# Out rows in the space of x and adjacency, a deeper ring of rows, and another order on VectorE

**Trace summary.** How to read it: one execution, slowest core, us unless ns; L and a number is a source line. 1 busy time by engine, 2 the same in 40 slices (tenths; PEclk the granted TensorE clock), 3 DMA queues, 4 the chain that set the end, 5 groups by cost and what they waited for, 6 DMA issues and landing times.

```text
span 482.8 us, 12975 instructions
## 1 busy us (share of the span) xinstructions
PE 446.9 (93%) x3750; PEld 423.1 (88%) x3750; DVE 372.9 (77%) x1541; ACT 361.1 (75%) x981; POOL 301.7 (62%) x303
## 2 busy tenths in 40 slices
PE   4999999999999896875999999999999999999994
PEld 3878888888888786875999999999999999999994
DVE  3599999999999988847876777777777677777761
ACT  3777787887787776762777788787887887878863
POOL 0564777777776756677655665656656555666564
PEclk9999999999999998995999999999999999999998
DMA  7954766775554312222222222222222222222110
GB/s 228 311 120 138 229 209 185 210 227 166 165 155 139 98 41 79 72 83 73 79 68 78 67 65 72 79 76 67 75 66 73 76 72 77 64 67 75 56 42 5
DMA packets 66901, 52.22 MB, mean 108 GB/s; under 512 B 10680, under 2 KB 62530, under 8 KB 66832
## 3 DMA queue, kind: packets, MB, share of 16 engines
q1 hardware_dynamic: 56736, 34.19, 25.7%
q0 software_dynamic: 9088, 17.07, 9.8%
q10 hardware_dynamic: 1008, 0.14, 0.2%
HBM read 30.53 MB, written 22.66 MB: 110 GB/s over the span
## 4 chain that ended last, share of the span: by engine, by line
PE 61%; DVE 29%; issue 4%; POOL 2%; DMA 1%; ACT 1%; DVEq 1%; POOLq 0%; ACTq 0%
PE bank L1310 26%; PE bank L1296 17%; DVE row L707 6%; PE bank L1291 5%; PE bank L1272 3%; DVE pr L677 3%; PE bank L1214 3%; DVE st L684 3%; DVE st L715 2%; PE bank L1195 2%; POOL rows_by_group L479 1%; PE bank L1250 1%; DVE row L722 1%; DVE onehot L851 1%; PE bank L1222 1%
## 5 line engine op out<-in xcount | busy, mean ns | idle before, releaser
L488 POOL DMA_INDIRECT out_rows<-ob,out_ids x156 | 160.2, 1027 | 103.3 <-DVE ob L1043 54.5
L583 ACT ACTIVATE gT<-bank,wbuf 128x256 f32<-128x256 f32 (+1 forms) x368 | 132.5, 443 | 56.1 <-PE bank L1296 39.5
L479 POOL DMA_INDIRECT rows_by_group<-row,pos x128 | 126.0, 984 | 57.4 <-issue 39.6
L1310 PE MATMUL bank<-wbuf,gT 128*128 128x128 f32 x1248 | 155.9, 276 | 0.4 <-ACT gT L583 0.4
L1310 PEld LDWEIGHTS bank<-wbuf,gT 128*128 128x128 f32 x1248 | 148.6, 193 | 0.6 <-ACT gT L583 0.6
L1296 PE MATMUL bank<-xsT,w1buf 128*128 128x256 f32 x768 | 107.4, 289 | 0.0
L1043 DVE TENSOR_TENSOR ob<-bank,xb 128x256 f32<-128x256 f32 (+1 forms) x92 | 35.3, 384 | 79.1 <-PE bank L1310 69.7
L1296 PEld LDWEIGHTS bank<-xsT,w1buf 128*128 128x128 f32 x768 | 95.9, 190 | 0.2
L518 ACT ACTIVATE gz<-xin,bias,rstd 128x128 f32<-128x128 f32 x128 | 52.4, 481 | 0.0
L1009 DVE SCALAR_TENSOR_TENSOR xb<-rows,b_pair 128x128 f32<-128x128 f32 x156 | 48.3, 342 | 0.0
L994 DVE TENSOR_SCALAR xs<-rows 128x128 f32<-128x128 f32 x156 | 48.3, 356 | 0.0
(11 more groups left out here) (147 smaller groups left out, 657.6 us busy)
## 6 DMA issues: line engine op xcount, KB each, us to landing
rows<-rows_by_group SPq DMA_DIRECT2D x64, 132.0 KB
xin<-in_x SPq DMA_DIRECT2D x32, 256.0 KB, 3.8
ain<-in_adj SPq DMA_DIRECT2D x32, 256.0 KB, 4.2
rows_by_group<-pad_rows SPq DMA_DIRECT2D x14, 264.0 KB, 4.6
out_rows<-ob,out_ids POOLq DMA_INDIRECT x156
rows_by_group<-row,pos POOLq DMA_INDIRECT x128, 3.1
rows<-rows_by_group SPq DMA_DIRECT2D x28, 66.0 KB
experts<-in_L_ffn_W SPq DMA_DIRECT2D x1, 1024.0 KB, 7.6
```

What stands on the lines that cost most here:

```text
L479: pool.indirect_dma_start(rows_dram, bass.IndirectOffsetOnAxis(ap=pos[:, pair % 4, g:g + 1], axis=0), row[:, r, b, E:E + ROW], None).then_ ...
L488: pool.indirect_dma_start(out, bass.IndirectOffsetOnAxis(ap=out_ids[:, c % (2 * BUFS), j:j + 1], axis=0), ob[:, m, j], None, bounds_check= ...
L583: last = act.activation(gT[:, t, s, h, 0:size], ps_h[t][s][:, h, 0:size], ACT.Gelu, bias=wbuf[:, m, s, PACK - HT + h:PACK - HT + h + 1])
L1310: last = pe.matmul(ps_y[t][:, j], gT[:, t, s, h, j * P:(j + 1) * P], wbuf[:, m, s, HID + h * P:HID + (h + 1) * P], start=s + h == 0, stop= ...
```

**Starting point.**

- median of 3 runs: 485.24 us (484.22 to 485.25)
- profiled execution: 484.72 us, span 482.8 us
- mean granted TensorE clock: 0.982
- TensorE busy: 446.9 us (93%)
- VectorE busy: 372.9 us (77%)
- ScalarE busy: 361.1 us (75%)
- GpSimd busy: 301.7 us (62%)

**Reference program.**

```python
x = x + gnn(layernorm(x), adj)       # gnn: h = LN(x); x + relu((adj @ h) @ W_rel + b_rel + h @ W_root)
xn = layernorm(x)
idx = top_k(xn @ Wg + bg, 2)
h = gelu(xn @ W1[e] + b1[e])         # HID = 256, exact gelu
out = x + xn + sum over the 2 experts e of (h @ W2[e] + b2[e])
```

**Patch.** Out rows get 16 buffers, which lie where `xin` and `ain` lay; rows get 8 buffers, out ids 20. In VectorE's loop over chunks, the norm of chunk c and the low part of chunk c-1 come first, then `finish`, the first weights, and the out ids and `xb` of chunk c-2. Around the start of the second stage VectorE's work, some of ScalarE's and some of TensorE's rank work is put in another order; the table's steps are spread otherwise, and the last of them falls to chunk 12 at the latest (`DROPS`).

```diff
-DROPS = 11
-FREE7 = 15
+DROPS = 12
+FREE7 = 16
 BUFS = 4
+ROWBUFS = 8
+OUTBUFS = 16
+IDBUFS = OUTBUFS + BUFS
...
-        xin = sb("xin", [P, LOADS, UB, P])
-        ain = sb("ain", [P, LOADS, UB, P])
+        x_adj = sb("x_adj", [P, 2, LOADS, UB, P])
+        xin, ain = x_adj[:, 0], x_adj[:, 1]
...
-        rows = sb("rows", [P, BUFS, CJ, ROW])
+        rows = sb("rows", [P, ROWBUFS, CJ, ROW])
...
-        ob = sb("ob", [P, BUFS, CJ, P])
+        ob = x_adj[:, :, :, :, :].rearrange("p w l (u j) c -> p (w l u) j c", j=CJ)
...
             experts_of(2)
             gelus(0)
+            chunk_xT(2)
+            gelus(1)
             weights(2, 1).then_inc(s_w2, 1)
-            chunk_xT(2)
             experts_of(3)
-            gelus(1)
...
-            dve.wait_ge(s_b2, 3)
-            numbers_of(0)
-            chunk_rest(0, numbers[0][0])
-            steps(1)
             low_part(1)
-            steps(1)
-            for b in range(0, UB, 2):
-                stats2(UNITS - 2, b)
-                steps(1)
+            chunk_normed(2)
+            numbers_of(2)
             for b in range(UB):
                 x1(UNITS - 1, b)
                 steps(1)
+            first_weights(2)
+            low_part(2)
+            chunk_normed(3)
+            for n in range(UNITS - 2, UNITS):
+                for b in range(0, UB, 2):
+                    stats2(n, b)
+                    steps(1)
+            numbers_of(3)
+            first_weights(3)
+            steps(4)
             means2(UNITS - 2)
-            for b in range(0, UB, 2):
-                stats2(UNITS - 1, b)
-                steps(1)
+            means2(UNITS - 1)
+            dve.wait_ge(s_b2, 3)
+            numbers_of(0)
             numbers_of(1)
-            steps(1)
-            numbers_of(2)
-            steps(1)
-            chunk_rest(1, numbers[1][0])
-            means2(UNITS - 1)
-            for c in range(2, CHUNKS + 4):
-                spots = {2: (0, 2, 0), 3: (0, 0, 3), 4: (3, 3, 3), 5: (3, 0, 0), 6: (2, 0, 0)}.get(c, (2, 2, 2))
-                if c > 2 and c < CHUNKS:
+            for c in range(4, CHUNKS + 4):
+                count, later = {4: (2, 0), 5: (5, 4), 6: (5, 0), 7: (2, 0)}.get(c, (4, 3))
+                if c < CHUNKS:
+                    chunk_normed(c)
+                if c <= CHUNKS:
+                    low_part(c - 1)
+                if c < CHUNKS:
                     numbers_of(c)
-                if c >= 4:
-                    finish(c - 4)
-                steps(spots[0])
+                if c == 4:
+                    chunk_rest(0)
+                finish(c - 4)
+                steps(count)
                 if c < CHUNKS:
-                    if c == DROPS:
-                        for _ in rest:
-                            pass
-                    if c == DROPS + 2:
-                        drops()
-                    prepare(c)
-                steps(spots[1])
-                if 3 <= c <= CHUNKS:
-                    low_part(c - 1)
-                steps(spots[2])
+                    first_weights(c)
+                if c == 4:
+                    chunk_rest(1)
+                if c == DROPS:
+                    for _ in rest:
+                        pass
+                if c == DROPS + 2:
+                    drops()
+                if c - 2 < CHUNKS:
+                    chunk_rest(c - 2)
+                steps(later)
...
             chunk_transpose(2)
-            ranks(PAIR_UNITS - 2)
             down(0)
...
                 if c == 3:
+                    ranks(PAIR_UNITS - 2)
+                if c == 4:
                     counts(PAIR_UNITS - 2)
-                if c == 4:
+                if c == 6:
                     ranks(PAIR_UNITS - 1)
-                if c == 5:
+                if c == 7:
                     counts(PAIR_UNITS - 1)
```

More of the change, by code:

```diff
@@ L130, in scattered @@
 def scattered(c):
-    return 16 * sum(tiles(i) for i in range(c % BUFS, c, BUFS))
+    return 16 * sum(tiles(i) for i in range(c % OUTBUFS, c, OUTBUFS))
 def build(nc, x, adj, W_rel, b_rel, W_root, gamma, beta, Wg, bg, W1, b1, W2, b2, table, ids, pad, out):
@@ L254, in build @@
         chunk_tab = sb("chunk_tab", [1, CHUNKS * 4], I32)
-        rows = sb("rows", [P, BUFS, CJ, ROW])
+        rows = sb("rows", [P, ROWBUFS, CJ, ROW])
         rows_u = rows[:, :, :, :].bitcast(U32)
-        out_ids = sb("out_ids", [P, 2 * BUFS, CJ], U32)
+        out_ids = sb("out_ids", [P, IDBUFS, CJ], U32)
         w1buf = sb("w1buf", [P, BUFS, 2, 2, HID], F32R)
@@ L344, in build @@
         s_tbm = sem("chunk_table_in_row")
-        s_rows = sems("rows_in", BUFS)
+        s_rows = sems("rows_in", ROWBUFS)
         s_w = sem("weights_copied")
@@ L356, in build @@
         s_ob = sem("out_rows_ready")
-        s_out = sems("out_rows_scattered", BUFS)
+        s_out = sems("out_rows_scattered", OUTBUFS)
         s_turn_pool = sem("pool_wait_done")
@@ L427, in load_rows @@
             def load_rows(c):
-                m, size = c % BUFS, tiles(c) * P
-                if c >= BUFS:
-                    sp.wait_ge(s_xb, c + 1 - BUFS)
+                m, size = c % ROWBUFS, tiles(c) * P
+                if c >= ROWBUFS:
+                    sp.wait_ge(s_xb, c + 1 - ROWBUFS)
                 first = sp.value_load(chunk_tab[0:1, 4 * c:4 * c + 1], min_val=0, max_val=NG * REGION - size)
@@ L445, in _ @@
                 load_rows(c)
-            for m in range(BUFS):
-                sp.wait_ge(s_out[m], 16 * sum(tiles(c) for c in range(m, CHUNKS, BUFS)))
+            for m in range(OUTBUFS):
+                sp.wait_ge(s_out[m], 16 * sum(tiles(c) for c in range(m, CHUNKS, OUTBUFS)))
         @block.gpsimd
@@ L483, in _ @@
             for c in range(CHUNKS):
-                m = c % BUFS
+                m = c % OUTBUFS
                 pool.wait_ge(s_ob, c + 1)
@@ L487, in _ @@
                 for j in range(tiles(c)):
-                    pool.indirect_dma_start(out, bass.IndirectOffsetOnAxis(ap=out_ids[:, c % (2 * BUFS), j:j + 1], axis=0),
+                    pool.indirect_dma_start(out, bass.IndirectOffsetOnAxis(ap=out_ids[:, c % IDBUFS, j:j + 1], axis=0),
                                             ob[:, m, j], None, bounds_check=TOKENS - 1, oob_is_err=False)\
@@ L977, in _ @@
             numbers = {}
[L979 to L986, removed]
             def chunk_normed(c):
-                t, m, nt = c % 2, c % BUFS, tiles(c)
-                dve.wait_ge(s_rows[m], 16 * (c // BUFS + 1))
+                t, m, nt = c % 2, c % ROWBUFS, tiles(c)
+                dve.wait_ge(s_rows[m], 16 * (c // ROWBUFS + 1))
                 if c >= 2:
@@ L996, in chunk_normed, with chunk_rest @@
                 last.then_inc(s_xs, 1)
-            def chunk_rest(c, g):
-                m, nt = c % BUFS, tiles(c)
-                i = c % (2 * BUFS)
+            def chunk_rest(c):
+                m, nt, i = c % ROWBUFS, tiles(c), c % IDBUFS
+                g = numbers[c][-1]
                 if c < EARLY:
@@ L1008, in chunk_rest @@
                 for j in range(nt):
-                    last = dve.scalar_tensor_tensor(xb[:, m, j], rows[:, m, j, 0:P], rows[:, m, j, MID:MID + 1],
+                    last = dve.scalar_tensor_tensor(xb[:, c % BUFS, j], rows[:, m, j, 0:P], rows[:, m, j, MID:MID + 1],
                                                     b2_pair[:, bass.ds(g, 1)].rearrange("p o c -> p (o c)"),
@@ L1017, in numbers_of, with first_weights @@
                 numbers[c] = values(mybir.EngineType.DVE, c, slice(3 if c < AHEAD else 1, 4, 2), NG - 1)
[L1019 to L1023, removed]
+            def first_weights(c):
+                m, skip = c % BUFS, LEFT_OUT[tiles(c)]
+                if c >= BUFS:
+                    dve.wait_ge(s_y, c + 1 - BUFS)
+                e = nc.s_assert_within(numbers[c][0], 0, E - 1, skip_runtime_bounds_check_because="the table holds experts")
+                if tiles(c) == CJ:
+                    dve.tensor_copy(w1buf[:, m, 0], w1_hl[:, bass.ds(e, 1)].rearrange("p o w c -> p (o w) c"))
+                dve.tensor_copy(wbuf[:, m, 0, skip:PACK],
+                                experts[:, bass.ds(e, 1), skip:PACK].rearrange("p o c -> p (o c)")).then_inc(s_w, 1)
             def low_part(c):
@@ L1037, in finish @@
             def finish(c):
-                t, m, nt = c % 2, c % BUFS, tiles(c)
+                t, m, nt = c % 2, c % OUTBUFS, tiles(c)
                 dve.wait_ge(s_y, c + 1)
-                if c >= BUFS:
+                if c >= OUTBUFS:
                     dve.wait_ge(s_out[m], scattered(c))
                 dve.wait_ge(s_xb, c + 1)
-                dve.tensor_tensor(ob[:, m, 0:nt], ps_y[t][:, 0:nt], xb[:, m, 0:nt], ALU.add).then_inc(s_ob, 1)
+                dve.tensor_tensor(ob[:, m, 0:nt], ps_y[t][:, 0:nt], xb[:, c % BUFS, 0:nt], ALU.add).then_inc(s_ob, 1)
             choices = {}
```

**Estimate beforehand.** The prediction took TensorE as the bound, with gain only from its two stops: 4.2 + 7.8 + 4 = 16 us, less 4.5 us returned, leaves 11.5 us. It forecast 474 us, 470 to 479 in 8 cases of 10.

**Outcome.**

| | before | after |
|---|---|---|
| median | 485.25 us (484.22 to 485.91, 4 runs) | 472.43 us (471.48 to 472.81, 4 runs) |
| profiled execution, span | 484.72 us, 482.8 us | 472.05 us, 470.1 us |
| mean granted TensorE clock | 0.982 | 0.995 |

The account below looks back on a forecast made before the run.

Parts of the forecast that it names:

- the first stop: TensorE stops 4.22 us before the transpose of chunk 2, waiting for its norm on VectorE; claimed as gain, plus 2 us behind it.
- TensorE's work is not shortened: TensorE is busy throughout from 300 to 400 us and nothing shortens its work there, so the gain comes from the stops.
- The second stop: TensorE stops 7.77 us while VectorE's finish waits for a scatter from four out buffers; sixteen buffers remove it.
- 16 us to be had: Total gain claimed between about 185 and 235 us: 4.2 + 7.8 + 4 us.
- 4 us of slow matmuls and short waits: Some 2 us from slow up and down matmuls after the second stop, 2 us from the first stop's restart and short waits.
- 4.5 us return: Losses set against the gain: about 1 us at chunk 2's up, about 1 us at the last ranks, 2.5 us on VectorE.
- The wait of the up of chunk 2: ScalarE copies chunk 2's second weights behind a set of gelus, so its up waits about 1 us.
- that of the last ranks for VectorE's mark of the groups: The ranks of the last pair wait for the mark, about 1 us.
- The third term: VectorE gets seven table steps between finishes, about 4.1 us against TensorE's 3.4, over three to four chunks: 2.5 us lost.
- The sum: Gains of 16 us less returns of 4.5 us leave 11.5 us.
- The way to the other side: Each transpose waits 0.3 us for the low part over some 75 later chunks, 22 us lost, near 496 us; slower 0.04.

**Why the prediction was right.**

Forecast were 474 us, 470 to 479; measured were 472.43 us. The main cause of the measured gain: two stops of TensorE at the start of the second stage, 4.2 and 7.8 us with slow matmuls behind them, are gone, the second through the deeper ring of out rows and the first through the new order, on VectorE above all. The stretch from the transpose of chunk 0 to that of chunk 16 went from 74.4 to 60.8 us; 16 out buffers alone, in the old order, brought it to 66.4 us and the kernel to 477.9 us (484.7 before), and the order takes the rest. With the new order but 5 out buffers the first stop was gone and a stop of 8.9 us stood at the down of chunk 7. The total is right in part by luck: errors in its parts ran against each other, as the points below show.

- *TensorE's work is not shortened, so the gain is in the stops.* Right: from chunk 16 to the last down it took 222.2 us before and 221.7 after. The Trainium skill, Perfetto Trace Analysis, section Optimization Strategy, says that a kernel can have several regimes and that one should look for the gaps of the engine that matters within a regime. The traces agree: TensorE was 93% busy over the whole span and 94% after, and the gain lay in some 50 us of it.
- *The second stop comes from the ring of four out buffers, since out scatters queue behind row scatters.* Right: with 5 buffers in the old order the wait shrank from 7.77 to 4.1 us, with 16 it was gone. A finish went on 2.3 us after the second scatter of chunk 0 began (216.81 to 219.15 us before). The Trainium skill, DMA: Bandwidth & Descriptors, section on the anatomy of one DMA, puts the fixed cost of a DMA from GpSimd at about 2 us, most of it the receipt of the write. The trace agrees: out scatters of the changed kernel landed 2.1 to 4.5 us after issue, 2.3 in the median; no run here shows which part of it is the receipt.
- *16 us to be had: the stops of 4.2 and 7.8 us, and 4 us of slow matmuls and short waits behind them.* Near: 14.9 us. The granted clock was 0.83 from 185 to 195 us and 0.58 from 215 to 225 us before, and 1.00 in both after. For the second stop the prediction put 7.8 + 2 = 9.8 us; the 16 out buffers alone gave 8.0 us by chunk 16. For the first it put 4.2 + 2 = 6.2 us; at the transpose of chunk 3 the new order was 7.0 us ahead of the old order with 16 buffers.
- *4.5 us return.* Too much: of the lead of 7.0 us at chunk 3, 5.6 us were left at chunk 16, so 1.3 us returned. The wait of the up of chunk 2 was 0.48 us, not 1, and that of the last ranks for VectorE's mark of the groups 0.34 us, not 1. The third term, 2.5 us, was for chunks in which VectorE has seven steps of the table and takes 4.1 us where TensorE takes 3.4. VectorE did: its finishes of chunks 4 to 7 stood 5.35 (0.93 of it a wait), 3.69 and 4.23 us apart. TensorE was held up with it, its transposes of chunks 8 and 11 being 12.1 us apart, where three wide chunks later on (13 to 16) took 10.3. But with the old order and 16 buffers these three chunks took 12.3 us, so nothing was lost against it there. What was given back, 2.2 us, went between chunks 3 and 7, where one iteration has nine steps and the ranks of the last pairs fall; 0.8 us of it came back by chunk 16. (The 3.82 us from which the prediction worked out its 4.1 held five steps, not six.)
- *Missed: the end.* SyncE waits at the end for each out buffer's scatters. From the last down to the end it took 7.5 us with 4 buffers, 7.6 with 5, 8.1 with 8 and 9.1 with 16: about 0.13 us a buffer, 1.6 us in this change. The prediction had no term for it. With 8 buffers the kernel took 470.93 us, as there was still no wait for a buffer.
- *The sum.* The parts make 14.9 - 1.3 - 1.6 = 12.0 us, and 0.7 us more came ahead of chunk 0 and behind chunk 16, against a forecast of 16 - 4.5 = 11.5 us. What was put too high on the stops (1.1 us) and not put at all on the end (1.6 us) nearly made up for what was put too high on the returns (3.2 us). The forecast left the order 6.2 - 4.5 = 1.7 us net; with 16 out buffers it was worth 5.5 us.
- *The way to the other side, transposes waiting 0.3 us for the low part over 75 chunks.* It did not come: TensorE waited 2.6 us for low parts in all. With the norm behind the first weights and the low part behind the table's steps in the loop, the waits were 11.6 us and the kernel took 488.1 us, and with the steps behind that low part 7.1 us and 479.2 us. So the early start alone did not pay: in both loops its lead of 7 us over the old order was lost by chunk 16, and only with norm and low part at the head of the loop was most of it kept.
- *What the sum did not say:* the two gains do not simply add. With 5 buffers the new order took 480.91 us and the old one 480.82 us. Of these two, VectorE began the last positions at 208.2 us in the new order and at 203.6 in the old, so out scatters began later (219.6 against 215.1 us), and a short ring takes back what the order gave. The sum held because the ring was deep enough.

The new order in the loop with the old start of the stage was not tried, so how the order's 5.5 us divide between start and loop stays open. Nor were the eight row buffers, or the new order on ScalarE and TensorE, tried alone; VectorE waits for rows in no trace.

**What to carry to other kernels.**

When a queue works in order and late work of one stage stands ahead of the first work of the next, size the buffers between by when that queue gets to them, not by the steady pace; a ring of 8 reached far enough here, one of 5 did not, and each further buffer, with a semaphore and a final wait of its own, cost about 0.13 us. Where an engine interleaves feeding work with side work that waits for the fed engine, put the feeding work first: with the feeding work behind the side work this kernel took 15.7 us longer. Before two gains are added, ask whether the same late event ends both waits.

**What the runs showed of the hardware.**

Many out buffers are not free at the end: with twelve more, each with a semaphore and a final wait of its own, the time from the last scatter's end to the end of the span went from 4.14 to 5.75 us. Whether the wait or the semaphore costs it was not separated. A wait for a scatter can be put down to "issue" (10.34 us in the new order with 5 buffers); the start of the scatter that holds the buffer showed what it was. After 7.77 us without work TensorE's group of twelve up matmuls took 2.91 us against 1.66, and the down matmuls behind it 2.70 us against 1.95, at a granted clock that averaged 0.58 from 215 to 225 us, so about 2 us were paid on top of the stop.
